# Token loads of a cross-attention block: a partition-major layout in memory, and the order of the first loads

### What does this kernel compute?

```python
x = _attn(_ln(x, g1, b1), _ln(x, g1, b1), Wq1, Wk1, Wv1, Wo1, bo1) + x
x = _attn(_ln(x, g2, b2), context, Wq2, Wk2, Wv2, Wo2, bo2) + x
x = _geglu_ff(_ln(x, g3, b3), Wp, bp, Wf, bf) + x
```

### What does the change do?

The host lays out each core's tokens as `[group][partition][tile in group][256 values]`. A partition's part of a group is then one run of 4 KB. The four x loads keep their sizes and destinations. The load of `w_v` goes behind the four x loads, before `w_qk`. SP then waits until the fourth x load has landed before it issues `x_own` and all that follows.

```diff
-    x_dram = x.rearrange("(t p) d -> p t d", p=P)
...
             for g in range(GROUPS):
-                sp.dma_start(x_stage[:, 4 * g:4 * g + 4, :], x_dram[:, 4 * g:4 * g + 4, :]).then_inc(x_loaded[g], 16)
+                sp.dma_start(x_stage[:, 4 * g:4 * g + 4, :], x[g]).then_inc(x_loaded[g], 16)
                 if g == 0:
                     sp.dma_start(vec_cols[:, :], cols).then_inc(vec_loaded, 16)
-                    load_wv(0)
+            load_wv(0)
             load_qk(0)
-            sp.dma_start(x_own[:, :, :], x_dram[:, 0:Q_TILES, :]).then_inc(own_loaded, 16)
+
+            sp.wait_ge(x_loaded[GROUPS - 1], 16)
+            sp.dma_start(x_own[:, :, :], x[0, :, 0:Q_TILES, :]).then_inc(own_loaded, 16)
             sp.dma_start(bias_b[:, :, :].rearrange("p n d -> p (n d)"), bias.partition_broadcast(P)).then_inc(bias_loaded, 16)
             load_qk(1)
             load_wo(0)
...
-        per_core.append({**arrays, "x": _np.ascontiguousarray(_np.concatenate([x[own:], x[:own]]))})
+        turned = _np.concatenate([x[own:], x[:own]]).reshape(GROUPS, 4, P, DIM).transpose(0, 2, 1, 3)
+        per_core.append({**arrays, "x": _np.ascontiguousarray(turned)})
```

### What does the profiler show before the change?

One profiled execution on the slowest core, in us unless ns is written; L12 is line 12 of the kernel. 1 busy time (PEld: TensorE's weight loads), 2 busy tenths in 40 slices (PEclk: granted clock), 3 DMA queues, 4 the chain that ended last, 5 costly groups with the idle time before them and its releaser, 6 DMA issues.

```text
span 565.1 us, 9649 instructions; the slowest of 8 cores (562.8 to 565.1 us)
## 1 busy us (share of the span) xinstructions
PE 529.2 (94%) x3550; PEld 420.7 (74%) x3550; DVE 375.4 (66%) x659; ACT 301.3 (53%) x574; POOL 291.4 (52%) x228
## 2 busy tenths in 40 slices
PE   0599999999999999999999999999999999999778
PEld 0478877877877778787777977787878787776467
DVE  3886566657666574765847376578868677788844
ACT  1455547465473645646455447565564646566531
POOL 5150573746637465464877003756657475578500
PEclk9999999999999999999999999999999999999969
DMA  8522302113030130302211022031211272110000
GB/s 211 165 57 57 75 20 57 38 48 76 2 78 25 50 74 11 94 2 70 53 36 35 0 66 60 29 77 25 64 37 50 73 239 69 25 45 11 1 1 20
DMA packets 21052, 31.40 MB, mean 56 GB/s; under 512 B 3085, under 2 KB 13454, under 8 KB 20750
## 3 DMA queue, kind: packets, MB, share of 16 engines
q1 hardware_dynamic: 21006, 30.79, 21.2%
HBM read 15.53 MB, written 0.26 MB: 28 GB/s over the span
## 4 chain that ended last, share of the span: by engine, by line
PE 87%; DVE 7%; ACT 2%; DMA 2%; issue 1%; SPq 0%; DVEq 0%; ACTq 0%
PE attn_out L764 19%; PE work L818 12%; PE scores L744 11%; PE work L831 11%; PE max_scores L781 9%; PE scores L750 9%; DVE part_max L1107 3%; PE work L868 2%; PE work L842 2%; PE scores L831 2%; PE max_scores L930 2%; DMA v_sb<-x 2%; PE work L860 1%; PE scores L911 1%; DVE stats L1073 1%
## 5 line engine op out<-in xcount | busy, mean ns | idle before, releaser
L717 POOL TENSOR_TENSOR sums<-sums,probs 128x512 f32<-128x512 f32 (+1 forms) x194 | 252.6, 1302 | 111.6 <-ACT probs L956 104.0
L956 ACT ACTIVATE probs<-scores 128x512 f32<-128x512 f32 (+1 forms) x232 | 136.9, 598 | 118.0 <-PE scores L750 98.7
L1107 DVE TENSOR_REDUCE part_max<-max_scores 128x1 f32<-128x512 f32 (+2 forms) x256 | 146.7, 626 | 41.5 <-PE max_scores L781 40.3
L744 PE MATMUL scores<-q_hi,k_both 128*128 128x256 f32 (+1 forms) x464 | 132.4, 308 | 0.7 <-ACT probs L956 0.7
L750 PE MATMUL scores<-q_lo,k_one 65*128 65x256 f32 (+1 forms) x464 | 120.9, 283 | 0.3 <-DMA q_lo<-max_rows 0.2
L1158 DVE TENSOR_TENSOR k_both<-work,k_both 64x512 fp32r<-64x512 f32 (+2 forms) x122 | 76.6, 628 | 63.2 <-ACT k_both L1009 61.6
L744 PEld LDWEIGHTS scores<-q_hi,k_both 128*128 128x128 f32 (+1 forms) x464 | 86.9, 187 | 30.9 <-issue 23.5
L764 PE MATMUL attn_out<-probs,v_sb 128*64 128x256 f32 x824 | 106.5, 388 | 0.0
L750 PEld LDWEIGHTS scores<-q_lo,k_one 65*128 65x128 f32 (+1 forms) x464 | 87.3, 188 | 3.1 <-issue 0.7
L781 PE MATMUL max_scores<-k_both,q_hi 128*128 128x512 f32 (+2 forms) x256 | 80.9, 391 | 2.2 <-DVE part_max L1107 0.8
L1009 ACT CAST k_both<-work 64x512 fp32r<-64x512 f32 (+2 forms) x122 | 64.8, 531 | 31.2 <-PE work L818 29.6
(11 more groups left out here) (144 smaller groups left out, 664.9 us busy)
## 6 DMA issues: line engine op xcount, KB each, us to landing
k_one<-k_both SPq DMA_DIRECT2D x64, 128.0 KB, 2.3
k_one<-k_both SPq DMA_DIRECT2D x48, 100.0 KB, 2.2
w_qk<-wqk SPq DMA_DIRECT2D x16, 256.0 KB, 2.8
v_sb<-x SPq DMA_DIRECT2D x4, 512.0 KB, 9.8
w_v<-wv SPq DMA_DIRECT2D x8, 256.0 KB, 2.6
w_o<-wo SPq DMA_DIRECT2D x16, 128.0 KB, 2.0
v_sb<-wp SPq DMA_DIRECT2D x1, 2048.0 KB, 10.3
k_one<-k_both SPq DMA_DIRECT2D x16, 100.5 KB, 2.2
```

The lines of the kernel that those rows point to most:

```text
L717: nc.gpsimd.tensor_tensor(acc, probs[0:rows, (g - 1) % RING, :] if t == 1 else acc, probs[0:rows, g % RING, :], ALU.add).then_inc(sums_add ...
L744: nc.tensor.matmul(dst, k_both[b][a][:, cut], q_hi[b][a][:, :], start=True, stop=False)
L956: nc.scalar.activation(probs[0:m, g % RING, :], score_banks[g % 2][0:m, :], ACT.Exp, scale=SCALE).then_inc(probs_ready, 1)
L1107: nc.vector.tensor_reduce(part_max[:, a * Q_TILES + i, j:j + 1], max_banks[n % 3][:, 0:width], AX.X, ALU.max).then_inc(max_taken, 1)
```

### How fast was the old version?

| what | value |
|---|---|
| median of 3 runs | 568.79 us |
| the profiled execution's own time | 567.39 us |
| its span on the slowest core (core 4) | 565.1 us |
| spans of the eight cores | 562.8 to 565.1 us |
| PE, DVE, ACT, POOL busy | 94%, 66%, 53%, 52% of the span |

### What was predicted before the run?

The load of x, then DVE back to back to the w_v split, was taken to bound the start, with a rigid rest. Slowest core 565.1 to 563.2 us, 1.9 less; 568.79 - 1.9 = 566.9 us, range 565.1 to 569.0.

### What happened to the run time?

The edit hardly moved the run time (-0.42%).

The changed kernel took 565.7 us (median of 6 runs) beside 567.76 of the kernel before. The ratio is 0.9958, with an interval of 0.9944 to 0.9972. By the ratio that is 2.4 us faster (1.6 to 3.2); 1.9 were forecast. The medians alone are 2.1 apart. One of the six runs took 619.52 us, in a slower state that executions of these kernels fall into now and then, and the ratio leaves such runs out. The same file, run again later, gave 0.9965 (0.9951 to 0.9978), or 2.0 us. The forecast of 566.9 us stands 1.2 above the measured 565.7; 1.0 of it is the kernel before, which has a median of 567.76 over six runs and had 568.79 over the first three. The profiled execution took 565.52 us, its span is 563.3.

What follows compares the result with a forecast made beforehand.

Steps and rivals of the forecast that it cites:

- The place: Start of the chain: the load of x, 2.25 to 11.25 us, then DVE back to back to the w_v split.
- x 1 near 7.0: Second x load, formerly landing at 11.25 us, lands at 7.0 with 4 KB runs and w_v out of its way.
- The pace taken from wp: Load rate behind x 0: 3.9 us a MB, from wp's 16 KB runs landing 10.3 us after issue on core 4.
- the upper bound: Landing of x 1 at the old pace of 1 KB rows, 8.0 us a MB: 9.15 us.
- w_v as the last to arrive, 0.4 us after DVE: Before the w_v split: DVE ready at 11.7 us, w_v landing at 12.1, so the split at about 12.2.
- The rigid stretch: From w_v split to first exponential: unchanged 36.7 us, so time won before the split shows at the core's end.
- The held loads at no cost: Loads behind SP's wait, until about 11.1 us, come in time: cost zero, or 2.3 us if the cover went.
- The slowest core at 563.2: End of the span on the slowest core: 563.2 us, 1.9 less than 565.1.
- Rival A: x loads: long runs bring nothing, x 1 at 9.15, w_v at 14.8; time 568.4 us, same; chance 0.15.
- Rival B: DVE's wait before the w_v split: w_v lands late, at 16.3 us; time 570.5 us, slower; chance 0.11.
- Rival C: After the split: a shifted core's lower granted clock gives the gain back; time 568.0 us, same; chance 0.08.
- Rival D: Loads at core 6's pace: x 1 at 6.1, w_v at 9.1, split near 11.0; time 565.6 us; chance 0.12.

Runs made afterwards that it cites:

- e5: Changed kernel with x 1 the last of the four x loads, SP waiting for it: 1.3 us above before, 3.2 to 3.6 above the changed kernel.
- e6: Changed kernel with w_v issued only after SP's wait for x 3: median 567.27 us, 1.1 to 1.5 us above the changed kernel.
- e7: Changed kernel run once more, unedited, as measure for later runs: ratio 0.9965 to the kernel before, median 566.25 us.
- e4: Changed kernel without the wait on SP for x 3: ratio 0.9962 to the kernel before.
- e1: Changed kernel's token layout only; w_v keeps its place ahead of x 1 and SP does not wait: 1.1 us below before.
- e3: Kernel before plus only the wait on SP for x 3, layout and order unchanged: 0.6 us gained, interval 0.1 to 1.1.
- e8: Changed kernel with ACT's root table loaded early and group 0 normalised before group 1's statistics: ratio 0.9958 to the kernel before.
- e2: Kernel before with only w_v moved behind the four x loads, 1 KB rows, no SP wait: 1.0 us below before.
- e9: Changed kernel with 256 unused bytes after each 1 KB token row, so short runs lie 1.25 KB apart: ratio 0.9970 to the kernel before.
- e10: e8 with two of POOL's four fills of ones moved behind its last low part, w_v ahead of x 3: ratio 0.9953 to the kernel before.
- e11: Changed kernel with the first split of w_v done by POOL instead of DVE: ratio 0.9962 to the kernel before.
- e12: Changed kernel with group 0 normalised first, two fills later, w_v ahead of x 3 and split by POOL: 564.39 us, ratio 0.9937 to before.

### Why the prediction came out as it did

- **The place.** Right: the load of x on the chain, then DVE back to back. The 4.67 us from x 1 to the split stayed (4.66 to 4.68 on cores 0, 2 and 4). e5 moved the time by 3.2 to 3.6 us for splits 3.4 to 3.9 later; e6 moved it by 1.1 to 1.5 for 1.8 to 2.3 in the mean split, for which see e6.
- **x 1 near 7.0.** It came at 7.1 to 7.5 on seven cores (one of them behind DVE's own end, 7.27), 8.5 on the eighth. The pace taken from wp, 3.9 us a MB, was too good: (7.48 - 4.92) / 0.538 = 4.8 on the mean, and the slowest core paid (8.48 - 4.57) / 0.538 = 7.3, near the upper bound. In e7 one core passed the 9 us that the prediction had set as the sign of a wrong pace (9.06).
- **w_v as the last to arrive, 0.4 us after DVE.** This step failed. Its landing was right, 12.2 for a forecast of 12.1, but DVE was ready at 11.8 to 13.2, since x 1 was later than forecast. The two come nearly together on the fast cores, and on the slowest there is 1.0 us to spare. The split at 12.17 on the mean is that of the forecast, by the other of its two causes; that it fits so well is in part luck.
- **The rigid stretch.** It held on seven cores and failed on core 3: 49.76 - 12.05 = 37.71 us. See the last section. In this profile core 3 had 1 us to give; it did not set the time.
- **The held loads at no cost.** Right: bias_b took 6.2 us instead of 13.0 and was there at 18.1, its use began at 36.91. SP, forecast to be busy until 26.8, was free at 20.2. That the 6.96 us of the last context issue came from a full queue was a reading of the row, and no run shows it. e4 says the wait buys nothing either.
- **The slowest core at 563.2.** It is 563.3. The forecast named core 6 by its old end; it became core 2, with the latest x 1. The close fit is luck: the split there was 1.0 us later than the 12.2 of the sum, and 550.1 us lay behind it, 0.8 less than the 550.9 that the sum used. The size, 1.9, is under the first measurement of 2.4 and at the second of 2.0.
- **Rival A and the rule beside it.** The Trainium skill ("DMA: Bandwidth & Descriptors", Specifications) has 512 B suffice for line rate, by which the layout would bring nothing. The runs disagree: the layout alone gave 1.1 us (e1), and a MB took 59 to 60 us of engine time in every run with 1 KB rows, 55 to 56 with 4 KB. With equal ns a KB in one short window of the trace before, the prediction had seen no difference in the packets; over nine microseconds there is one.
- **Rival B.** Its place was shown and its price measured by e6. It did not come, since w_v landed at 12, not behind 15.
- **Rival C.** Its mechanism is real, but it did not set the time. Core 4 split 4.16 us earlier and its span fell by only 3.2, as 550.1 us lay behind the split where there had been 549.2. Core 2, now the slowest, had 550.1 both times.
- **Rival D.** The measured 565.7 us is next to its 565.6, but its mechanism did not come: x 1 landed no earlier than 7.1 (it wanted 6.1), w_v at 11.5 to 12.2 (9.1), and no split was earlier than 11.78 (11.0). Its 11.0 was also too early by its own rows: the root at 8.25, the short reciprocal and the 15.94 - 13.05 = 2.89 from normalisation to split give 11.3.

### What carries over to other kernels?

Ask which load the first long wait ends with, and count the bytes in front of it in the queue: here, moving a quarter MB out of its way (1.0 us) was worth as much as the better layout (1.1), and a load moved back needs its own cover counted, to the microsecond. A wait on the issuing engine that holds later loads back brought nothing measurable where the first ones were ahead in the queue in long runs. Before filling an idle stretch of VectorE, look what GpSimd does in it.

### What did the runs show of the hardware?

**The granted clock can fall back just after it rose.** Core 3 of the changed kernel, then core 6, which did not fall; columns are the stretch, its length, busy us (instructions) of PE, its weight loads, DVE, ACT and POOL, then the granted clock, DMA share and GB/s.

```profile
26.00:30.00 4.00, 4.00 (x16) 3.07 (x16) 2.79 (x6) 2.86 (x5) 2.12 (x3) 0.63 0.22 50
...
26.00:30.00 4.00, 3.69 (x20) 2.69 (x19) 3.77 (x8) 3.32 (x6) 3.08 (x3) 1.00 0.29 66
```

On core 3 part of this stretch ran at 1.2 GHz instead of 2.4. PE had stood 1.84 us for DVE before 25.16 and was not dense before that. That pause alone does not decide it: core 0, which did not fall, had stood 2.35 us. The pause and the eight transposes of group 3, on core 3 and then on core 0:

```profile
25.16 0.83 PE L797 MATMUL scores<-ident,v_sb 128*128 128x128 f32 x4 [1.84 <-DVE q_lo L1159]
25.78 1.91 PE L797 MATMUL work<-ident,v_sb 128*128 128x128 f32 x8
...
25.30 0.66 PE L797 MATMUL scores<-ident,v_sb 128*128 128x128 f32 x4 [2.35 <-DVE q_lo L1159]
25.80 1.04 PE L797 MATMUL work<-ident,v_sb 128*128 128x128 f32 x8
```

The cost is 1.0 to 1.3 us from the split to the first exponential: 36.7 became 37.7 to 38.1, on none of 8 cores before and in e1, e3, e6 and e8, one in the first profile after, two in e2, e4, e7, e9 and e10, three in e5. In e11 and e12, which have no such split on DVE, the granted clock fell below 1.00 between 22 and 30 us on three cores and on one. No edit here made it come or go at will, so what sets it stays open.

**The end has two lengths.** From the first exponential it is 512.0 to 513.0 us on some cores and 513.4 to 514.3 on others, in every kernel: core 0 after ends 561.2 - 48.94 = 512.3 behind it at a mean granted clock of 0.990, core 6 562.6 - 48.85 = 513.75 at 0.988. The difference lies between 530 and 550 us: there the mean granted clock was 0.74 to 0.75 on every core with the short end and 0.65 to 0.66 on every core with the long one, in the profile before and in the one after. This is the 1.2 us or so of rival C. Which core gets which changes from one execution to the next; what decides it is not shown.

**GpSimd holds up VectorE.** A normalising instruction of 0.40 us took 1.57 while POOL wrote one partition's row of ones, and four took 2.40 us instead of 1.38 beside a POOL subtraction. The Trainium skill ("SBUF — State Buffer", Who interferes with whom) says that the two share a port pair, that this kind of VectorE instruction may use it, and that the second to ask is blocked for the other's whole instruction. The traces of e8, e10 and e11 agree: in e8 the long instruction ends at 9.06, just behind POOL's end at 8.90, and in e10, with POOL done at 5.2, it is gone.
